# A bidirectional gated recurrence with two layer norms: transposes by TensorE in place of DMA, another order of work at the end, another queue for the first loads

**Profiler page.** The page is one execution under the profiler, slowest core; times in us unless marked ns, Lnnn a source line. Parts: engine busy times, 40 slices in busy tenths (PEclk is TensorE's granted clock), DMA queues, the critical chain, the costliest instruction groups (busy, mean ns, idle before and its releaser), DMA issues.

```text
span 590.8 us, 7215 instructions; the slowest of 8 cores (586.8 to 590.8 us)
## 1 busy us (share of the span) xinstructions
PE 555.8 (94%) x2560; PEld 250.2 (42%) x2560; DVE 357.1 (60%) x391; ACT 302.4 (51%) x317; POOL 45.7 (8%) x88
## 2 busy tenths in 40 slices
PE   2799999999999999999999999999999999999980
PEld 0334444444444444444444444444444444444430
DVE  0154444431777777777777776386566656665784
ACT  2153000003777777776777674354248445743677
POOL 3005000001111111111111021000001000100010
PEclk9999999999999999999999999999999999999995
DMA  8999900002544444444444319985218911970163
GB/s 160 181 288 223 162 4 1 0 1 40 81 75 75 87 74 77 81 72 72 72 71 73 53 34 196 246 227 139 70 35 154 274 37 37 182 245 1 31 183 143
DMA packets 39539, 62.90 MB, mean 106 GB/s; under 512 B 19536, under 2 KB 19536, under 8 KB 39504
## 3 DMA queue, kind: packets, MB, share of 16 engines
q0 software_dynamic: 12096, 25.17, 26.0%
q1 hardware_dynamic: 27264, 37.23, 24.3%
q10 hardware_dynamic: 144, 0.04, 0.0%
HBM read 68.72 MB, written 8.39 MB: 131 GB/s over the span
## 4 chain that ended last, share of the span: by engine, by line
PE 82%; DMA 9%; ACT 3%; DVE 2%; issue 2%; POOL 1%; ACTq 0%; DVEq 0%; SPq 0%; POOLq 0%
PE ps L357 37%; PE ps L390 14%; PE ps L342 9%; PE ps L401 7%; PE ps L399 7%; PE ps L299 7%; DMA A<-Wld 5%; DMA A<-Wxf 3%; DMA A<-x 1%; DVE A L622 1%; POOL A L290 1%; ACT A L473 1%; DVE A L627 1%; DVE A L618 1%; POOL A L269 0%
## 5 line engine op out<-in xcount | busy, mean ns | idle before, releaser
L357 PE MATMUL ps<-A,SL 128*128 128x512 bf16 x1024 | 221.2, 379 | 0.0
L357 PEld LDWEIGHTS ps<-A,SL 128*128 128x128 bf16 x1024 | 100.2, 98 | 120.8
L390 PE MATMUL ps<-A 128*128 128x512 bf16 x512 | 112.9, 379 | 2.1 <-DMA A<-Wld 1.2
L551 DVE TENSOR_SCALAR A<-ps,vecs_sb 128x512 bf16<-128x512 f32 x64 | 47.1, 748 | 77.8 <-PE ps L299 46.5
L390 PEld LDWEIGHTS ps<-A 128*128 128x128 bf16 x512 | 49.9, 98 | 63.1 <-issue 3.1
L448 ACT ACTIVATE A<-ps,vecs_sb 128x2048 f32<-128x2048 f32 x16 | 31.5, 1968 | 83.3 <-PE ps L357 83.1
L299 PE MATMUL ps<-A 128*128 128x512 bf16 x256 | 58.1, 387 | 16.2 <-DMA A<-Wxf 14.8
L571 DVE TENSOR_TENSOR A<-A 128x2048 f32<-128x2048 f32 x16 | 36.7, 2292 | 45.9 <-ACT A L456 45.9
L342 PE MATMUL ps<-A 128*128 128x512 bf16 x256 | 55.4, 379 | 0.0
L451 ACT ACTIVATE A<-ps,vecs_sb 128x2048 f32<-128x2048 f32 x16 | 31.5, 1968 | 32.1 <-PE ps L357 32.1
L299 PEld LDWEIGHTS ps<-A 128*128 128x128 bf16 x256 | 25.0, 99 | 48.8 <-issue 21.0
(11 more groups left out here) (73 smaller groups left out, 427.2 us busy)
## 6 DMA issues: line engine op xcount, KB each, us to landing
A<-x SPq DMA_DIRECT2D x29, 512.0 KB, 10.6
A<-xt SPq DMA_DIRECT2D x16, 512.0 KB, 10.2
wt_sb<-Wffn SPq DMA_DIRECT2D x16, 256.0 KB, 2.7
out<-SL POOLq DMA_DIRECT2D x6, 512.0 KB, 7.9
out<-A POOLq DMA_DIRECT2D x6, 512.0 KB, 9.0
A<-Wxf POOLq DMA_DIRECT2D x8, 256.0 KB, 19.0
A<-Wxb POOLq DMA_DIRECT2D x8, 256.0 KB, 11.9
SL<-Wgxf POOLq DMA_DIRECT2D x8, 256.0 KB, 4.6
```

What stands on the lines that cost most here:

```text
L357: mm = e.matmul(bank(4 * g + t), slab_ap[2 * g + n % 2][:, k * 128:(k + 1) * 128], xb.ap()[:, k * 2048 + t * 512: k * 2048 + (t + 1) * 512 ...
L390: mm = e.matmul(tile_pair(it)[:, h * 512:(h + 1) * 512], lhs, rhs[:, h * 512:(h + 1) * 512], start=k == 0, stop=k == CH - 1)
L551: e.tensor_scalar_add(xb.ap()[:, o * 2048 + q * 512: o * 2048 + (q + 1) * 512], bank(u % 8), vcol(bias, o)).then_inc(s_xb, 1)
```

**Starting point.**

| | before |
|---|---|
| time, median of 3 runs | 591.73 us (591.18 to 591.82) |
| profiled execution, time | 592.37 us |
| its span (first to last instruction, slowest core) | 590.8 us |
| TensorE busy | 555.8 us (94%) |
| VectorE busy | 357.1 us (60%) |
| ScalarE busy | 302.4 us (51%) |
| hardware DMA queue q1 | 37.23 MB, 24.3% of the 16 engines' span |
| software DMA queue q0 (GpSimd's) | 25.17 MB written, 26.0% |
| idle time of TensorE before line 299 (first product) | 16.2 us, of it 14.8 us put down to the DMA of Wxf |

**Task.**

```python
def _rglru(x, a_logit, Wx, bx, Wgx, bgx, Wga, bga, Wo, bo, reverse):
    a_expit = jax.nn.sigmoid(a_logit)
    x = x @ Wx + bx
    gate_x = jax.nn.sigmoid(x @ Wgx + bgx)
    gate_a = jax.nn.sigmoid(x @ Wga + bga)
    a = gate_a * a_expit
    xin = jnp.sqrt(1.0 - a * a) * (gate_x * x)
    h = _linear_scan(a, xin, reverse)
    return h @ Wo + bo
...
xg = gelu(x)
u = (_rglru(xg, fwd weights, reverse=False) + _rglru(xg, bwd weights, reverse=True)) / 2 + x
y = gelu(u) @ ld_W + ld_b + x
x1 = _layernorm(x + y)
w = (weights >= 0.0) * 2.0 - 1.0
f = clip((x1 @ w.T) * scale + bias, -100, 100)
out = _layernorm(x1 + f)
```

**Modification.** Three things are done. A 128x128 unit matrix is made by GpSimd, and each tile of x1 is turned by 8 matmuls of 128 columns on TensorE (items "T"), with x1 as the stationary operand and the unit matrix as the moving one; the result is copied from PSUM by ScalarE, for tiles 12 and 13 by VectorE. The DMA transposes go away. Tiles 0 to 11 are turned in two halves through PSUM bank 3, and the W items of quarters 1 to 3 use three banks in place of four. At the end, the last F items begin while their successors are still being turned, the second layer norm of tiles 12 to 15 has an order of its own, and its last step goes to VectorE for tiles 12, 13 and 15. At the start, the first eight pieces of x go through GpSimd's queue between the slabs of Wxf, in the order of use. (Cut to its core; `mean2` is the last part of the old `res2`.)

```diff
@@ -23,15 +23,19 @@
 
 
 
-PLAN = [("L", t) for t in range(4)]
-for q in range(1, 4):
-    for g in range(4):
-        PLAN += [("W", q, 2 * g), ("W", q, 2 * g + 1), ("F", 4 * q - 4 + g)]
-    PLAN += [("L", 4 * q + t) for t in range(4)]
+
+
+PLAN = []
+for q in range(4):
+    PLAN += [("L", 4 * q), ("L", 4 * q + 1), ("L", 4 * q + 2)]
+    if q < 3:
+        PLAN += [("T", 4 * q, 0), ("L", 4 * q + 3), ("T", 4 * q, 1)]
+        for g in range(4):
+            PLAN += [("W", q + 1, 2 * g)] + [("T", 4 * q + g + 1, 0)] * (g < 3)
+            PLAN += [("W", q + 1, 2 * g + 1)] + [("T", 4 * q + g + 1, 1)] * (g < 3) + [("F", 4 * q + g)]
 LAST = list(range(12, 16))
-PLAN += [("F", t) for t in LAST]
-
-FIN = {t: t - 4 for t in range(4, 16)}
+PLAN += [("T", 12, None), ("L", 15), ("T", 13, None), ("F", 12), ("T", 14, None), ("F", 13), ("T", 15, None),
+         ("F", 14), ("F", 15)]
 
 
...
-    TILES = [it for it in PLAN if it[0] != "W"]
+    TILES = [it for it in PLAN if it[0] in ("L", "F")]
 
     def tile_pair(it):
         return bank(4 + 2 * (TILES.index(it) % 2), 2)
+
+    def turn_bank(t, h):
+        return bank(3) if t < 12 else bank(2 * (t % 2), 2)
+
+    def wbank(q, o):
+        return bank(o if q == 0 else (8 * q + o) % 3)
...
@@ -211,16 +233,10 @@
 
     def sync_program(e):
 
-        x0 = x_hbm.ap()[:, 0:1024]
-        e.dma_start(xp_ap[0][:, 0:512], x0[:, 0:512]).then_inc(d_xp[0], 16)
-        e.dma_start(xp_ap[0][:, 512:1024], x0[:, 512:1024]).then_inc(d_xp0b, 16)
-        for j in range(1, 16):
-            if j == 4:
-
-                e.wait_ge(d_wx[5], 16)
-            if j >= 8:
-                e.wait_ge(s_gelu, j - 6)
-            e.dma_start(xp_ap[j % 8], x_hbm.ap()[:, j * 1024:(j + 1) * 1024]).then_inc(d_xp[j % 8], 16)
+        e.wait_ge(d_xp[6], 16)
+        for j in range(8, 16):
+            e.wait_ge(s_gelu, j - 6)
+            e.dma_start(xp_ap[j % 8], x_hbm.ap()[:, j * 1024:(j + 1) * 1024]).then_inc(d_xp2[j % 8], 16)
 
         e.dma_start(ldb_sb[:], row(0)).then_inc(d_rows[0], 16)
         for n in range(16):
...
@@ -242,21 +258,15 @@
         e.dma_start(fsc_row, row(1)).then_inc(d_rows[1], 16)
         e.dma_start(fbi_row, row(2)).then_inc(d_rows[2], 16)
         for t in range(16):
-
             e.wait_ge(s_x1, t + 1)
-            if 4 <= t < 12:
-                e.wait_ge(s_ff, t - 3)
-            if t >= 12:
-                e.wait_ge(s_wo, 32)
-            e.dma_start_transpose(x1t(t // 4)[:, :, (t % 4) * 128:(t % 4 + 1) * 128], x1(t)
-                                  ).then_inc(d_x1t[t % 4], 16)
             if t < 12:
                 load_xr(e, t + 4)
             if t % 4 == 3:
                 for i in range(t + 3, min(t + 7, 16)):
                     load_xf(e, i)
-        for t in LAST:
-            store(e, t)
+        for t, s_applied, n in ((12, s_o_dve, 1), (13, s_o_dve, 2), (15, s_o_dve, 3), (14, s_o14, 1)):
+            e.wait_ge(s_applied, n)
+            e.dma_start(tokens(out_hbm, t), ff(t)).then_inc(d_last[t - LAST[0]], 16)
         for i in range(len(LAST)):
             e.wait_ge(d_last[i], 16)
 
...
@@ -264,10 +274,24 @@
         return bass.AP(rows_hbm, j * D, [[0, 128], [1, D]])
 
     def gpsimd_program(e):
-
-        for k in range(CH):
-            e.dma_start(A4.ap()[:, k * 1024:(k + 1) * 1024], slab("Wxf", k)).then_inc(d_wx[k], 16)
-        e.wait_ge(d_xp[5], 32)
+        e.memset(unit_sb[:], 1.0).then_inc(s_unit, 1)
+        e.wait_ge(s_unit, 1)
+        e.affine_select(out=unit_sb[:], in_=unit_sb[:], pattern=[[1, 128]], compare_op=ALU.is_equal, fill=0.0,
+                        base=0, channel_multiplier=-1).then_inc(s_unit, 1)
+
+
+        x0 = x_hbm.ap()[:, 0:1024]
+        for j in range(8):
+            for k in (2 * j, 2 * j + 1):
+                if j == 0:
+                    e.dma_start(xp_ap[0][:, k * 512:(k + 1) * 512], x0[:, k * 512:(k + 1) * 512]
+                                ).then_inc(d_xp0b if k else d_xp[0], 16)
+                elif k % 2 == 0:
+                    e.dma_start(xp_ap[j], x_hbm.ap()[:, j * 1024:(j + 1) * 1024]).then_inc(d_xp[j], 16)
+                if k < CH:
+                    e.dma_start(A4.ap()[:, k * 1024:(k + 1) * 1024], slab("Wxf", k)).then_inc(d_wx[k], 16)
+
+        e.wait_ge(d_xp2[5], 16)
         for oc in range(CH):
             e.dma_start(A4.ap()[:, 8192 + oc * 1024: 8192 + (oc + 1) * 1024], slab("Wxb", oc)
                         ).then_inc(d_wx[8 + oc], 16)
...
-                e.wait_ge(s_g2, 8 * q + o - 3 if o >= 4 else 8 * (q - 1) + o + 5)
+
+                e.wait_ge(s_g2, 8 * q + o - 2 if (q, o) >= (1, 3) else 3)
                 for k in range(CH):
-                    e.matmul(bank(o % 4), wtile(wof, o, k), hcol(A1, q, k), start=k == 0, stop=False)
+                    e.matmul(wbank(q, o), wtile(wof, o, k), hcol(A1, q, k), start=k == 0, stop=False)
                 for k in range(CH):
-                    mm = e.matmul(bank(o % 4), wtile(wob, o, k), hcol(A2, q, k), start=False, stop=k == CH - 1)
+                    mm = e.matmul(wbank(q, o), wtile(wob, o, k), hcol(A2, q, k), start=False, stop=k == CH - 1)
                 mm.then_inc(s_wo, 1)
             elif it[0] == "L":
                 t = it[1]
...
+            elif it[0] == "T":
+                t, h = it[1], it[2]
+                n = 2 * t + (h or 0)
+                if it == ("T", 0, 0):
+                    e.wait_ge(s_unit, 2)
+                    e.wait_ge(s_g2, 4)
+                if h == 0 or t >= 12:
+                    e.wait_ge(s_x1, t + 1)
+                if 0 < n < 24:
+
+                    e.wait_ge(s_x1t, n)
+                if t in (12, 13):
+                    e.wait_ge(s_g2, 32)
+                    e.wait_ge(s_x1t, 24)
+                if t >= 14:
+                    e.wait_ge(s_x1t_end, t - 13)
+                for k in range(CH) if h is None else range(4 * h, 4 * h + 4):
+                    c = k if h is None else k - 4 * h
+                    mm = e.matmul(turn_bank(t, h)[:, c * 128:(c + 1) * 128], x1(t)[:, k * 128:(k + 1) * 128],
+                                  unit_sb[:], start=True, stop=True)
+                mm.then_inc(s_turn if t < 12 else s_turn_end, 1)
             else:
                 t = it[1]
                 q, c = t // 4, (t % 4) * 128
                 pair_free(it)
-                e.wait_ge(d_x1t[t % 4], 16 * (q + 1))
+                if t < 12:
+                    e.wait_ge(s_x1t, 2 * t + 2)
...
+        def turned(t, h):
+            e.wait_ge(s_turn, 2 * t + h + 1)
+            if h == 0 and t >= 4:
+
+                e.wait_ge(s_ff, t - 3)
+            e.activation(x1t(t // 4)[:, 4 * h:4 * h + 4, (t % 4) * 128:(t % 4 + 1) * 128],
+                         turn_bank(t, h).rearrange("p (k t) -> p k t", k=4), AF.Identity).then_inc(s_x1t, 1)
+
+        def turned_end(t):
+            e.wait_ge(s_turn_end, t - 11)
+            e.activation(x1t(3)[:, :, (t % 4) * 128:(t % 4 + 1) * 128],
+                         turn_bank(t, None).rearrange("p (k t) -> p k t", k=CH), AF.Identity).then_inc(s_x1t_end, 1)
...
-        rstd2(LAST[-1])
-        apply2(LAST[-1])
+
+        relu(12)
+        turned_end(14)
+        relu(13)
+        square2(12)
+        turned_end(15)
+        relu(14)
+        square2(13)
+        rstd2(12)
+        relu(15)
+        rstd2(13)
+        square2(14)
+        square2(15)
+        rstd2(14)
+        rstd2(15)
+        apply2(14)
 
...
+        def turned_end(t):
+            e.wait_ge(s_turn_end, t - 11)
+            e.tensor_copy(x1t(3)[:, :, (t % 4) * 128:(t % 4 + 1) * 128],
+                          turn_bank(t, None).rearrange("p (k t) -> p k t", k=CH)).then_inc(s_x1t_end, 1)
...
-        res2(LAST[-1])
-        nmean2(LAST[-2])
-        var2(LAST[-1])
-        nmean2(LAST[-1])
+
+        def apply2(t, n):
+            e.wait_ge(s_rstd2, t + 1)
+            e.wait_ge(s_mean_end, n)
+            e.tensor_scalar(ff(t), ff(t), stat(1, t, 0), stat(1, t, 4), ALU.subtract, ALU.mult).then_inc(s_o_dve, 1)
+
+
+        scaled(12)
+        biased(12)
+        scaled(13)
+        biased(13)
+        res2(12)
+        mean2(12)
+        scaled(14)
+        biased(14)
+        var2(12)
+        res2(13)
+        mean2(13)
+        scaled(15)
+        biased(15)
+        var2(13)
+        res2(14)
+        mean2(14)
+        res2(15)
+        mean2(15)
+        apply2(12, 1)
+        var2(14)
+        apply2(13, 2)
```

More of the change, by code:

```diff
@@ L56, in build_program @@
     ldb_sb = nc.alloc_sbuf_tensor("ldb_sb", [128, 1024], F32)
+    unit_sb = nc.alloc_sbuf_tensor("unit_sb", [128, 128], BF16)
     wt_sb = nc.alloc_sbuf_tensor("wt_sb", [128, 512], F32)
@@ L141, in build_program @@
     d_xp = [sem(f"d_xp{i}") for i in range(8)]
+    d_xp2 = [sem(f"d_xp2{i}") for i in range(8)]
     d_xp0b = sem("d_xp0b")
@@ L150, in build_program @@
     d_rows = [sem(f"d_rows{i}") for i in range(3)]
-    d_x1t = [sem(f"d_x1t{i}") for i in range(4)]
     d_out = [sem(f"d_out{i}") for i in range(4)]
@@ L183, in build_program @@
```

(98 more changed lines are left out.)

**After the run.** Change in run time: +3.0%.

The changed kernel takes 609.51 us (median of 4, 609.21 to 610.42), beside 591.78 us for the kernel before: ratio 1.0304, 95% interval 1.0286 to 1.0322, so about 18 us slower. The span of the profiled execution's slowest core is 608.9 us (590.8 before). The forecast was 592.4 us, and its range ended at 596.2.

What follows compares the result with a forecast made beforehand. TensorE was taken to bound nearly the whole span, 555.8 of 590.8 us busy. The terms were 591.7 - 4 (start) + 8.5 (turning matmuls) - 3.5 (end) = 592.7, stated as 592.4 us, range 588.3 to 596.2.

Steps and rivals of the forecast that it cites:

- hardly different: Whole kernel: about 592.4 us against 591.7 before; chances 0.37 faster, 0.25 within 0.2%, 0.38 slower.
- The copies from PSUM fit into ScalarE's idle time: Middle: ScalarE's copies of turned tiles fit into its idle time; no us were added for them.
- 66 ns each and 8.5 us: Middle: 128 new 128-column matmuls with weight loads lengthen the run by 8.5 us, from between 6.9 and 12.5.
- 4 us gained at the start: Start: loads in order of use land x piece 4 near 30 or 28 us, not 32.8; 4 us gained.
- the wait for x as the end of the chain: Start: the chain is Wxf slabs until 24.6 us, then x piece 4, issued only there, landed at 32.8.
- 3 us from the end: End: vector work and bunched stores after the last matmul take about 13 us, not 16.1; 3 us gained.
- 0.5 us from a smaller wait for turned tiles: End: a smaller wait for turned tiles gains 0.5 us.
- VectorE free when the last tile's matmuls end: End: in the new order VectorE is free when F15 ends; before, tile 15's vector work began at 576.9 us.
- The alternative named as strongest: Middle and start: small matmuls at 54 ns and ordered loads saving 6 us give 588.5 us; no chance of its own.
- cheap matmuls: The alternative's term for the middle: the small matmuls run at 54 ns.
- a better start: The alternative's term for the start: the loads in order save 6 us.

Runs made afterwards that it cites:

- the kernel with the new order: Changed kernel with the transposes of x1 put back to the DMA, new start, end and three banks kept: 591.35 us beside 591.06, ratio 1.0005.

**Why the prediction was wrong.**

The forecast was "hardly different", 592.4 us; the kernel took 609.5 us beside 591.8 us, 3.0% more (2.9 to 3.2%).

**The main cause is the turning of x1 by TensorE, and the larger part of it is waiting, not matmuls.** With the DMA's transposes put back into the changed kernel, and everything else of the change kept, it took 591.35 us beside 591.06 us for the kernel before (ratio 1.0005, 0.9996 to 1.0015). So all of the 18 us hang on this one part. By the trace of the changed kernel the 18.1 us of span divide as follows:

| part | us | from |
|---|---|---|
| 128 turning matmuls, 56 ns each | +7.2 | 4 move the next item by 0.22 us, 8 more take 0.45 us |
| 12 waits of turning matmuls for ScalarE's copy, tiles 0 to 11 | +8.9 | 7.0 recorded + 12 times 0.16 |
| 3 waits of the last tiles for a copy | +4.1 | 1.50 + 0.47 + 1.67 + 3 times 0.16 |
| a wait of the last tiles before the change, gone | -1.1 | 0.93 + 0.16 |
| up to the first tile through ld_W, and its wait for the weight | +0.8 | 383.87 - 383.07 us |
| behind the last matmul | -2.3 | 13.8 - 16.1 us |

The sum is 17.6 us of 18.1. The 0.16 us is what a gap costs besides its recorded idle time: matmuls follow each other at 216 ns, and the last one before a gap ends only after 379 ns.

**"The copies from PSUM fit into ScalarE's idle time": this is the step that failed.** With it the forecast put TensorE's waits for the copies at nothing; they cost 13.0 us (8.9 and 4.1). It compared sums. ScalarE was only 51% busy, and a copy of half a tile takes 0.59 us. But the copies of both halves of a tile go through one PSUM bank, so the second half can't be turned before the first is copied, and ScalarE takes its instructions in order. The Trainium skill says so on the page "TensorE: Matmul & The Clock Gate", section "Architectural detail: the array is 16× 32×32, not 1× 128×128": the queues of ScalarE and VectorE are "strict FIFO". The trace agrees. A half tile is in PSUM at 412.3 us, the copy starts at 415.28, behind a Gelu and a Square that each wait for VectorE (0.61 and 0.44 us of idle ScalarE time); the next turning matmuls were due at 415.55 and start at 416.00. Such waits land on TensorE, which has almost no slack anywhere between 40 us and its last matmul. The order as cause was tested. With the copies of the first halves issued ahead of the Square and ahead of Ln and Exp of the first norm, the 12 waits became 4, but of up to 1.8 us each, and the kernel got only 2.2 us faster (607.2 us, ratio 1.0266): three of the waits moved to the second half's copy, which had been left behind Ln and Exp. With all copies ahead, those of the end too, the ratio fell from 1.0304 to 1.0186 (1.0149 to 1.0224), which is 7 us, and the recorded waits for copies from 10.6 to 2.7 us. Of the 11 us that remain (8.8 to 13.3) the matmuls are 7.2. What a second PSUM bank for the halves would have saved was not measured.

**The matmuls were sized well.** 66 ns each and 8.5 us were forecast; the trace has 56 ns and 7.2 us, near the lower bound of a quarter of a 512-column matmul (54 ns). The 98 ns of a weight load's record aren't its pace. The Trainium skill, "TensorE: Matmul & The Clock Gate", section "Back-to-back issue gap", gives about 56 ns for an isolated gap at 128 columns and 81 ns for a sustained stream of pairs with a weight load; in runs of 4 to 16 pairs here the first figure holds. When each turning matmul was issued twice, on top of all copies ahead, the kernel took 4.6 us more, with an interval of about 1.6 to 7.2. The traces account for less than 7.2 us: a wait of 2.1 us became one of 1.6, another of 0.6 us went, and a fall of TensorE's clock, 1.5 us, didn't come.

**4 us gained at the start, by the loads of x and Wxf in order of use: wrong in size and in sign.** With this part alone the kernel took 592.35 us beside 591.06 us (ratio 1.0021, 1.001 to 1.0032). The forecast took the wait for x as the end of the chain. But the DMA engines are full either way (shares of 1.03 to 1.07 in every 4 us from 12 to 24 us), and the first 64 matmuls need the same eight slabs and four pieces. In order of use the last slab of Wxf came at 28.1 us, and just before it TensorE stood nearly still: in the windows, 24 to 28 us, 0.97 us busy in the changed kernel and 4.00 before. After that the granted clock fell, on six of the eight cores (0.57 to 0.66 in the next 4 us); in the kernel before it fell on two, between 16 and 28 us. The windows of the changed kernel, and then those of the kernel before (PE, PEld, DVE, ACT, POOL busy; then PEclk, DMA share, GB/s):

```profile
24.00:28.00 4.00, 0.97 (x4) 0.19 (x2) 0.00 (x0) 1.02 (x1) 0.00 (x0) 1.00 1.00 238
28.00:32.00 4.00, 3.79 (x10) 1.44 (x11) 2.79 (x4) 1.29 (x2) 0.00 (x0) 0.57 0.86 307
```

```profile
24.00:28.00 4.00, 4.00 (x20) 1.82 (x19) 0.02 (x1) 0.00 (x0) 0.00 (x0) 1.00 0.81 172
28.00:32.00 4.00, 3.41 (x17) 1.47 (x16) 4.00 (x7) 1.06 (x1) 0.00 (x0) 1.00 0.98 230
```

At 0.57, near the lower level of 1.2 GHz, 10 matmuls were done in the 4 us where 17 were done before. The kernel with the new loads alone shows the same, 0.95 us busy in 24 to 28 us and a clock of 0.50 in the next 4. Over the whole first product, TensorE's idle time on the slowest core fell from 16.2 to 14.1 us, but the same 256 matmuls kept it busy for 60.6 us in place of 58.1: what was gained in waiting was given back. As the median of the cores nearly nothing moved, idle time 14.5 and 14.3 us, and the last matmul of the product starts at 73.7 and 73.5 us. Why the loads alone made the kernel slower by 1.2 us is not shown.

**3 us from the end: near in size, for another reason; 0.5 us from a smaller wait for turned tiles: wrong in sign.** The waits of the last tiles grew by 3.0 us (4.1 new, 1.1 gone). The time behind the last matmul fell by 2.3 us. The forecast had VectorE free when the last tile's matmuls end. It is, but by the other runs only because TensorE had been held up: with the DMA's transposes VectorE starts on tile 15 at 575.57 us, 1.7 us after the last matmul, and 15.3 us are left, only 0.8 less than before. With only the copies of the end moved ahead in the changed kernel, 4.1 us less passed between the start of tile 15's product with ld_W and the last matmul's end, 1.0 us of it came back behind it, and the kernel was 2.2 us faster (606.84 us, ratio 1.0266). The four stores also leave together now: from the end of the last activation to the end of the span pass 4.3 us (604.6 to 608.9), 3.0 before (587.8 to 590.8).

The alternative named as strongest, 588.5 us by cheap matmuls and a better start, had the cheap matmuls right; its better start didn't come, and it too had no term for the waits. The sums were loose by less than 1 us: the terms give 592.7, not 592.4, and the alternative's give 589.1.

**What to carry over.**

Work given to an engine that is 94% busy costs about its full length, here 7.2 us by the trace. A round trip through a second engine costs more if that engine works in order: look at what stands ahead of the copy in its queue and what that waits for, not at the engine's idle sum. If the next result goes into the same PSUM bank, the start of the copy that empties it is the number to forecast. When a chain names a DMA with the DMA engines full, another order of the same bytes only moves the wait; check what TensorE does in the time it no longer gets data.

**What the runs showed of the hardware.**

- Small matmuls of 128 columns with a weight load each follow each other at 56 ns (16 in 1.06 us, 8 in 0.61), though the record of each weight load is 98 ns long.
- A single idle time of 2.1 us in an otherwise busy stretch can be followed by a lower granted clock. With all copies ahead, all eight cores had this idle time (2.07 or 2.08 us). On four of them the clock fell, on the slowest core to 0.69 over 5 us, and the next 16 matmuls took 5.14 to 5.30 us; on the other four it stayed at 1.00, and they took 3.61. One of 1.6 us, in the run with doubled matmuls, was followed by no fall on any of the eight cores. What decides was not tested.
- A DMA transpose of a 128x1024 bf16 tile from SBUF to SBUF takes 4.2 us (median of 16) from issue to landing and was almost never waited for: 1.2 us of TensorE's time in the kernel with the new order.
- A table load of ScalarE takes 1.28 us in every trace. The Trainium skill, "ScalarE: Activation LUTs", section "What ACT_TABLE_LOAD costs", has the same 1283 ns for the load itself. The longest wait that was left after all reordering, 2.1 us, has this load ahead of the copy. It began only after ScalarE had stood idle for 3.14 us, waiting for VectorE to write what the Gelu behind the load reads.
